# The first four tiles' position and type rows from one-hot products on TensorE, and the set-up spread over the first tiles

### What does this kernel compute?

```python
# token embedding
x = word_emb[input_ids] + type_emb[token_type_ids] + pos_emb[position_ids]
h = layernorm(x, eps=1e-12) * gamma + beta
# attention: L=16, N=128, C=192, 12 heads of 16, over the axis of 16
qkv = layernorm(h) @ in_proj_weight.T + in_proj_bias
attn = softmax(normalize(q) @ normalize(k).T * exp(min(logit_scale, log 100)))
h = h + ((attn @ v) * head_scale) @ out_w.T + out_b
# second layer: 16 x 128 tokens, 3 causal heads of 64, gated top 2 of 3
h = h + moe_attention(layernorm(h)) @ Wp + bp
```

### Which lines change?

The position and type rows of tiles 0 to 3 are no longer gathered. Their ids are loaded along the free axis, copied to all partitions, and compared with the partition's number; the resulting one-hot matrices are multiplied with the position and type tables on TensorE, and the gathered word rows are added to the same PSUM bank by a product with the identity. VectorE reads the rows of these tiles from PSUM. The word gathers of tiles 0 to 3 are issued first, and the position-type gathers begin with tile 4. Clearing of padded buffers goes from VectorE's start to ScalarE (activations of a broadcast column), other set-up is spread between the steps of the first tiles, dummy products on TensorE (`keep_warm`) are placed at other points, and the steps stand in new orders on every engine. In the steady part the same steps are in the loop, with the cut between its rounds at another point.

```diff
+        pF = [psS[:, 0, 0:C], psS[:, 1, 0:C], psD[:, 0:C], psT[:, 1, 0:C]]
 sync:
             sp.dma_start(ids_w[:], word_ids).then_inc(s_ids, 16)
-            sp.dma_start(ids_p[:], pos_ids).then_inc(s_idx, 16)
-            sp.dma_start(type_row[:], type_emb.rearrange("a c -> (a c)").unsqueeze(0)).then_inc(s_rows, 16)
+            sp.dma_start(row_p[:], pos_rows[0:NF * P].partition_broadcast(P)).then_inc(s_prow, 16)
+            sp.dma_start(row_t[:], type_rows[0:NF * P].partition_broadcast(NTYPE)).then_inc(s_trow, 16)
+            sp.dma_start(type_tab[:], type_emb).then_inc(s_trow, 16)
...
+            sp.wait_ge(s_tb, 1)
+            sp.dma_start(pos_type_d.rearrange("(a p) c -> p a c", a=2), pos_type[:]).then_inc(s_ptd, 16)
 gpsimd:
             pool.wait_ge(s_ids, 16)
-            gather(0)
-            pool.wait_ge(s_idx, 32)
-            rows_of(pos_0[:], pos_emb, ids_p, 0, s_pt[0])
-            rows_of(type_0[:], type_emb, ids_t, 0, s_pt[0])
-            gather(1)
-
-            gather(2)
+            for t in range(NF):
+                gather(t)
...
             def word_ahead(t, b):
-                if 0 < t < T - 4:
-                    gather(t + 4)
+                if t < T - NF:
+                    gather(t + NF)
             def rows_ahead(t, b):
-                if 0 < t < T - 2:
+                if NF - 2 <= t < T - 2:
                     gather_pt(t + 2)
-            def first_ahead():
-                gather_pt(1)
-                gather(3)
-                gather_pt(2)
-                gather(4)
...
             def filling():
+                word_ahead(0, 0)
+                first_deviation()
                 word_ahead(1, 1)
                 word_ahead(2, 0)
-                first_deviation()
-                first_ahead()
                 deviations(0, 0)
                 third_deviation()
-                rows_ahead(1, 1)
+                word_ahead(3, 1)
                 deviations(1, 1)
+                word_ahead(4, 0)
+                squares(0, 0)
+                rows_ahead(2, 0)
...
 scalar:
+            def clear(to, n):
+                return act.activation(to, const_col[:, 0:1].broadcast_to([P, n]), ACT.Copy)
+            for b in range(2):
+                clear(qks[b][:].rearrange("p h x -> p (h x)").bitcast(F32), 4 * D * H)
+                clear(nmx[b][:].bitcast(F32), P // 2).then_inc(s_zq, 1)
+            clear(mm_sel[:].rearrange("p j n -> p (j n)").bitcast(F32), J * P // 2).then_inc(s_zs, 1)
...
 vector:
+            dve.wait_ge(s_prow, 16)
+            dve.tensor_scalar(hot_p[:], row_p[:], own_row[:, 0:1], None, ALU.is_equal).then_inc(s_hot, 1)
+            dve.wait_ge(s_trow, 32)
+            dve.tensor_scalar(hot_t[:], row_t[:], own_row[0:NTYPE, 0:1], None, ALU.is_equal).then_inc(s_hot, 1)
...
             def filling():
-                first_rows()
-                early_setup()
+                zero_weights()
                 embed_stats(0, 0)
                 centre(0, 0)
+                embed_stats(1, 1)
+                ones_columns()
                 centre_w()
                 normalise(0, 0)
                 stats2(0, 0)
-                embed_stats(1, 1)
                 centre(1, 1)
+                early_setup()
+                tables()
                 normalise2(0, 0)
...
 tensor:
             keep_warm(psT[:, 0, :], 20)
+            def first_rows(t):
+                at = slice(t * P, (t + 1) * P)
+                pe.matmul(pF[t], hot_p[:, at], pos_tab[:], start=True, stop=False)
+                pe.matmul(pF[t], hot_t[:, at], type_tab[:], start=False, stop=False)
+                pe.wait_ge(s_word[t], 16)
+                pe.matmul(pF[t], ident[:], word[:, t, :], start=False, stop=True).then_inc(s_fp, 1)
+            first_rows(0)
+            first_rows(1)
...
+            first_rows(2)
+            first_rows(3)
...
-            keep_warm(psT[:, 0, :], 40)
+            keep_warm(psT[:, 0, :], 8)
+            keep_warm(psT[:, 0, :], 5, 4 * P)
...
             def filling():
                 x_transpose(0, 0)
+                keep_warm(psT[:, 0, :], 2, 4 * P)
                 qkv_wide(0, 0)
                 qkv_narrow(0, 0)
+                keep_warm(psT[:, 0, :], 3, 4 * P)
                 x_transpose(1, 1)
+                keep_warm(psT[:, 0, :], 2, 4 * P)
                 qkv_wide(1, 1)
                 qkv_narrow(1, 1)
+                keep_warm(psT[:, 0, :], 15, 4 * P)
+                transposes(0, 0, 0)
+                keep_warm(psT[:, 0, :], 2, 4 * P)
+                scores(0, 0, 0)
                 x_transpose(2, 0)
+                transposes(0, 0, 1)
                 qkv_wide(2, 0)
-                transposes(0, 0, 0)
                 qkv_narrow(2, 0)
...
```

More of the change, by code:

```diff
@@ L63, in block_kernel @@
     NV = 6
+    NF = 4
+    NTYPE = type_emb.shape[0]
     ctx = ExitStack()
@@ L83, in block_kernel @@
         ids_c = sb("ids_c", [P, T], I32)
-        pos_0 = sb("pos_0", [P, C])
-        type_0 = sb("type_0", [P, C])
+        row_p = sb("row_p", [P, NF * P], I32)
+        row_t = sb("row_t", [NTYPE, NF * P], I32)
+        hot_p = sb("hot_p", [P, NF * P])
+        hot_t = sb("hot_t", [NTYPE, NF * P])
+        own_row = sb("own_row", [P, 1])
+        const_col = sb("const_col", [P, 2])
+        type_tab = sb("type_tab", [NTYPE, C])
         pos_tab = sb("pos_tab", [P, C])
@@ L151, in block_kernel @@
         nmt = two("nmt", [P, P], F16)
-        vaug = [sb(f"vaug{i}", [P, H, SLOT]) for i in range(NV)]
+        vaug = sb("vaug", [P, NV, H, SLOT])
         et = two("et", [P, J, 2, P])
@@ L172, in block_kernel @@
         s_zero = sem("weights_zeroed")
+        s_zc = sem("constants_set")
+        s_zm = sem("mask_rows_zeroed")
+        s_zs = sem("selectors_zeroed")
+        s_cc = sem("constant_columns")
+        s_zq = sem("mask_columns_zeroed")
+        s_prow = sem("position_rows_loaded")
+        s_trow = sem("type_rows_loaded")
+        s_io = sem("partition_numbers")
+        s_hot = sem("first_ids_compared")
+        s_fp = sem("first_position_type_products")
+        s_wl = sem("last_weight_row_loaded")
+        s_va = sem("value_ones")
         s_win = sem("w_in_loaded")
@@ L582, in filling @@
                 squares(4, 0)
-                rows_ahead(6, 0)
-                deviations(6, 0)
+                deviations(5, 1)
+                rows_ahead(7, 1)
+                word_ahead(7, 1)
+                word_ahead(8, 0)
                 unit_lo(3, 1)
                 squares(5, 1)
-            def stages(s, b):
[L589 to L593, removed]
-            def draining():
[L596 to L602, removed]
+                deviations(6, 0)
+                rows_ahead(8, 0)
+                causal_mask()
+                unit_lo(4, 0)
+                squares(6, 0)
+                deviations(7, 1)
+                unit_lo(5, 1)
+                squares(7, 1)
+                deviations(8, 0)
+            def stages(s, b):
+                rows_ahead(s + 1, 1 - b)
+                word_ahead(s + 1, 1 - b)
+                unit_lo(s - 2, b)
+                squares(s, b)
+                deviations(s + 1, 1 - b)
+            def draining():
                 unit_lo(13, 1)
@@ L660, in _, with fill_one, temperatures @@
             act.dma_start(beta_b[:], beta.partition_broadcast(P)).then_inc(s_misc, 16)
+            act.dma_start(ids_t[:], type_ids).then_inc(s_idx, 16)
             act.dma_start(lscale[:], logit_scale.rearrange("h a b -> (h a b)").partition_broadcast(P)).then_inc(s_misc, 16)
[L663 to L667, removed]
+            act.wait_ge(s_cc, 1)
+            def clear(to, n):
+                return act.activation(to, const_col[:, 0:1].broadcast_to([P, n]), ACT.Copy)
+            def fill_one(to, n):
+                return act.activation(to, const_col[:, 1:2].broadcast_to([P, n]), ACT.Copy)
+            for b in range(2):
+                clear(qks[b][:].rearrange("p h x -> p (h x)").bitcast(F32), 4 * D * H)
+                clear(nmx[b][:].bitcast(F32), P // 2).then_inc(s_zq, 1)
+            clear(mm_sel[:].rearrange("p j n -> p (j n)").bitcast(F32), J * P // 2).then_inc(s_zs, 1)
+            act.activation(vaug[:].rearrange("p i h x -> p (i h) x")[:, :, DA:SLOT],
+                           const_col[:, 0:1].unsqueeze(2).broadcast_to([P, NV * H, SLOT - DA]), ACT.Copy).then_inc(s_va, 1)
+            fill_one(vaug[:].rearrange("p i h x -> p (i h) x")[:, :, D:DA].rearrange("p k o -> p (k o)"), NV * H).then_inc(s_va, 1)
+            for b in range(2):
+                fill_one(oa[b][:, C:C + 1], 1)
+                clear(oa[b][:, C + 1:2 * P], 2 * P - C - 1)
+                fill_one(p_xn[b][:, :, C:C + 1].rearrange("p a o -> p (a o)"), 2)
+                for a in range(2):
+                    m = clear(p_xn[b][:, a, C + 1:2 * P], 2 * P - C - 1)
+                m.then_inc(s_va, 1)
+            def temperatures():
+                act.wait_ge(s_qsc, 1)
+                act.wait_ge(s_sb, 2)
```

(240 more changed lines are left out.)

168 lines of the change are left out of this document (75 added, 93 removed).

### What did one profiled run look like?

The page is one execution under the profiler, slowest core; times in us unless marked ns, Lnnn a source line. Parts: engine busy times, 40 slices in busy tenths (PEclk is TensorE's granted clock), DMA queues, the critical chain, the costliest instruction groups (busy, mean ns, idle before and its releaser), DMA issues.

```text
span 248.3 us, 6405 instructions
## 1 busy us (share of the span) xinstructions
PE 214.0 (86%) x2120; PEld 149.2 (60%) x2120; DVE 190.2 (77%) x618; ACT 154.1 (62%) x439; POOL 127.6 (51%) x160
## 2 busy tenths in 40 slices
PE   4916785999999999999999888796999994999983
PEld 4703343555666666666666554445999992677662
DVE  7845869899798999999998756129689688778861
ACT  0200355677988988898988886302776777575520
POOL 6789887565676777554442145015346333422420
PEclk9975559569999999999999999999999999999999
DMA  3664022111211222110000000100000000021111
GB/s 77 206 142 76 3 51 32 16 34 18 50 34 33 37 46 50 34 36 17 18 5 15 18 17 18 34 17 0 0 3 1 3 0 1 0 66 33 36 62 63
DMA packets 11435, 8.72 MB, mean 35 GB/s; under 512 B 3143, under 2 KB 10987, under 8 KB 11404
## 3 DMA queue, kind: packets, MB, share of 16 engines
q0 software_dynamic: 3024, 3.25, 7.1%
q1 hardware_dynamic: 7388, 4.58, 6.7%
q10 hardware_dynamic: 992, 0.51, 0.8%
HBM read 4.98 MB, written 1.77 MB: 27 GB/s over the span
## 4 chain that ended last, share of the span: by engine, by line
PE 47%; POOL 16%; DVE 14%; ACT 10%; issue 9%; DMA 4%; POOLq 0%; ACTq 0%; DVEq 0%
PE psB L1632 6%; PE psS L1697 5%; PE psT L1919 4%; PE psS L1643 4%; POOL word L433 3%; PE psT L1660 3%; PE psD L1674 3%; POOL qks L548 3%; ACT qks L710 3%; PE psS L1999 2%; PE psAC L1617 2%; POOL word L443 2%; POOL et L646 2%; PE psT L1661 2%; DVE nmx L1182 2%
## 5 line engine op out<-in xcount | busy, mean ns | idle before, releaser
L1182 DVE TENSOR_REDUCE nmx<-psS 128x4 f16<-128x512 f32 x48 | 32.9, 685 | 5.1 <-PE psS L1643 5.0
L548 POOL TENSOR_TENSOR qks<-unit,qks 128x384 f16<-128x384 f32 x16 | 14.8, 925 | 35.5 <-ACT qks L710 35.5
L725 ACT ACTIVATE et<-psT 128x512 f32<-128x512 f32 x48 | 28.7, 598 | 3.5 <-PE psT L1661 2.6
L715 ACT ACTIVATE qkt<-psB 128x512 f16<-128x512 f16 x48 | 28.8, 600 | 3.0 <-PE psB L1632 2.7
L443 POOL DMA_INDIRECT word<-pos_type_d,ids_c x15 | 24.5, 1636 | 3.4 <-issue 3.1
L1617 PE MATMUL psAC<-wi_f,xt 128*128 128x288 f32 x64 | 24.0, 506 | 1.4 <-ACT xt L676 1.4
L646 POOL TENSOR_TENSOR et<-et,p_fc 128x768 f32<-128x768 f32 x8 | 11.8, 1469 | 20.6 <-DVE p_fc L1522 20.6
L1632 PE MATMUL psB<-ident_h,qks 128*128 128x128 f16 x192 | 19.8, 228 | 2.2 <-POOL qks L548 1.3
L1674 PE MATMUL psD<-et,vaug 128*32 128x128 f32 x384 | 18.4, 290 | 0.1
L433 POOL DMA_INDIRECT word<-in_word_emb,ids_w x16 | 16.3, 1021 | 4.2 <-issue 3.2
L1660 PE MATMUL psT<-nmt,mm_lhs 64*128 64x128 f16 x192 | 17.1, 225 | 1.1 <-ACT et L725 0.6
(11 more groups left out here) (221 smaller groups left out, 599.0 us busy)
## 6 DMA issues: line engine op xcount, KB each, us to landing
hb<-h1t SPq DMA_DIRECT2D x16, 96.0 KB
out<-sq SPq DMA_DIRECT2D x8, 192.0 KB, 2.0
wi_f<-in_w_in SPq DMA_DIRECT2D x1, 288.0 KB
word<-in_word_emb,ids_w POOLq DMA_INDIRECT x16, 3.1
word<-pos_type_d,ids_c POOLq DMA_INDIRECT x15, 3.7
pos_type_d<-pos_type ACTq DMA_DIRECT2D x1, 192.0 KB, 3.2
w_f<-in_w_qk SPq DMA_DIRECT2D x1, 192.0 KB
wi_r<-in_w_in SPq DMA_DIRECT2D x2, 70.9 KB
```

The lines of the kernel that those rows point to most:

```text
L715: act.activation(qkt[b][:, g, :, :].rearrange("p a n -> p (a n)"), trb, ACT.Copy).then_inc(s_qkt, 1)
L725: act.activation(et[b][:, 2 * g:2 * g + 2, :, :].rearrange("q j p c -> q p j c"), psT[:, :, 0:2 * P].rearrange("q p (j c) -> q p j c", j=2 ...
L1182: dve.tensor_reduce(dst, psS[:, :, 0:2 * P].rearrange("q p (j c) -> q p j c", j=2), AX.X, ALU.max, negate=True).then_inc(s_mx, 1)
```

### How long did it take before?

| | |
|---|---|
| time, median of 3 runs | 251.57 us (251.2 to 252.24) |
| profiled execution | 250.04 us, span on the core 248.3 us |
| PE (TensorE) busy | 214.0 us, 86% |
| DVE (VectorE) busy | 190.2 us, 77% |
| ACT (ScalarE) busy | 154.1 us, 62% |
| POOL (GpSimd) busy | 127.6 us, 51% |
| mean granted TensorE clock | 0.938 |

### Faster or slower?

Run time went up by 0.91%.

| | before | after |
|---|---|---|
| time, median (5 runs each) | 251.55 us (251.15 to 252.24) | 253.69 us (253.01 to 255.15) |
| ratio after to before, 95% interval | | 1.0091 [1.0053, 1.0129] |
| profiled execution, time and span | 250.04, 248.3 us | 255.15, 252.4 us |
| first transpose of tile 0 | 20.29 us | 25.97 us |
| residual of tile 0 / of tile 15 (layer 1 ends) | 63.6 / 160.9 us | 66.4 / 164.0 us |

The change made the kernel 0.9% slower. Medians are of all runs of a kernel, ratios leave disturbed runs out, so the two need not agree to the last tenth.

A forecast was written before the change was run, and what follows sets the result against it. The prediction took the start as pipeline fill and later tiles as bound by TensorE (busy 7.07 of 7.2 us). Its terms, -6 - 3 + 1 = -8, took 251.6 to 243.5 us, range 239.0 to 249.0.

The forecast's parts named there:

- fit into idle time: In the fill: products of the first rows, clearing on ScalarE and set-up fit into idle time; no size given.
- The term of -6 us: Start of the fill: GpSimd, with fewer gathers, ends near 13.5 instead of 19.6 us; first transpose 6 us earlier.
- The term of -3 us: Tiles 1 to 5: freer GpSimd and a granted clock partly held up by added dummy products, together 3 us.
- The term of +1 us: No place named: queues in new orders give back about 1 us.
- The way to the other side that was named: Tiles 0 to 2: 15 dummies of 6.2 us and others delay them, clock still falls; 252.5 us, slower 0.07.

### Why was the prediction wrong?

The prediction was 243.5 us, from 251.6: first transpose 6 us earlier, 3 us more in the fill, 1 us given back by the new orders. Measured were 253.69 us, slower by 0.9% [0.5%, 1.3%].

**The main cause of the slowdown** is the one-hot products themselves, in TensorE's queue ahead of the first tile. Making the rows of four tiles takes TensorE 10.6 us at 1.2 GHz, and with the last weight row's product, the type row's product and the dummies behind them it is busy from 8.60 us until the first transpose at 25.97, which was at 20.29 before. With the position and type products left out, all else as changed, the first transpose came at 20.15 us and the kernel took 247.78 us: 5.8 us at the start became 5.9 us at the end by the medians (5.4 by the ratios).

**The step that failed** is the sentence that the products of the first rows, the clearing and the set-up "fit into idle time". The idle 7.21 us ahead of the first transpose was read as room on TensorE, and the products were given no length. They could have been priced from the trace of before, by its f32 product of the type row, 384 columns:

```profile
5.42 1.64 PE L1594 MATMUL psB<-type_row,one_row 1*128 1x384 f32 x2
```

By it, three f32 products of 192 columns for each of four tiles come to 9.8 us (an estimate, 12 times 0.82), more than the idle time. Nor was their start given a time: they began at 8.60 us, when the loaded ids had been compared, only 5.6 us ahead of the 14.2 us that were forecast for the transpose. The Trainium skill ("FP8 and Floating Point Precision", TensorE Precision Notes) says that a true f32 product takes four passes through the array. Here an f32 product took longer than that alone would make it: f16 dummies of 512 columns stood 0.43 us apart, by which four passes of 192 columns would take 0.64 us (an estimate), and the f32 products of 192 columns stood 0.93 us apart.

**The term of -6 us**, a first transpose at 14.2 us since GpSimd has fewer gathers ahead of its deviations, failed too, and not by the products alone. GpSimd's part of it was sound: in the kernel after it waited for VectorE's statistics (2.70 and 3.58 us of idle time) rather than for gathers. But freeing an engine moved the wait to the next one. VectorE centres the weights before it normalises tile 0, and that waits for another product. Even with the position and type products left out the centring began at 14.21 us, the rows were ready at 18.5, and the transpose came at 20.15 behind the dummies: 0.1 us earlier than in the kernel before, not 6.

**The term of -3 us**, for the fill behind the first transpose, held in size: the fill gave back 2.9 us (5.7 late at the first transpose, 2.8 at the first residual), and 3.6 us with the position and type products left out. Its mechanism, a clock held up by the added dummies, is shown in part: the granted clock was 1.00 from about 28 to 48 us, where before it had been 0.50 until 36 and from 44 to 52. Without the dummies between the steps of tiles 0 and 1 the kernel took 256.76 us, 3.1 us more, but only 1.0 us of that was there at the first residual. What the freer GpSimd gave by itself wasn't separated. Against the gain stood a loss that the sum doesn't have: one VectorE addition of 2.49 us instead of 0.56, with TensorE waiting 1.72 us behind it. What it cost at the end wasn't measured.

**The term of +1 us** for queues in new orders is about 0.3 up to the end of the first layer: 2.8 us late at the first residual, 3.1 at the last.

**The way to the other side that was named**, dummies that hold back tiles 0 to 2 while the clock still falls, happened in small part only. The 13 dummies just ahead of the first transpose held it back by 1.7 us (25.97 against the rows that VectorE had ready at 24.25); without them the kernel took 252.98 us, by the ratios 0.7% less than with them, with intervals that overlap. The 15 dummies that the branch was priced by took 3.41 us, not 6.2, as the clock was up by then, and ended 0.8 us before the rows behind them were ready. Slower was right for that branch, its main reason not.

So the sum with the measured terms is +5.7 - 2.9 + 0.3 = +3.1 us at the end of layer 1, in the profiled executions. The medians differ by 2.1: the profiled execution before, 250.04 us, was shorter than any of the five timed ones, and the one after the longest of its five. Open is whether the products would pay at 2.4 GHz: with TensorE kept busy ahead of them the clock rose, then fell again by the end of two short waits (0.85 and 0.69 us), and the kernel took 253.09 us.

### What carries over to other kernels?

Idle time on an engine is room only for work whose length has been written beside it, at the clock that this stretch grants: here 7.2 us of idle time met 10.6 us of products. When a bound is taken off one engine, look in written order at what the same step waits for on each of the others; the gain ends at the next of them. Where later tiles are bound by an engine that the start has to fill, time won or lost at the first tile can reach the end almost whole, as the 5.8 us of the products did; what else changes in the fill is a term of its own, as the 2.9 us given back here.

### What did the runs show of the hardware?

TensorE stayed at 1.2 GHz through uninterrupted work: in the kernel with dummies ahead of the products the granted clock was 0.50 from 12 to 24 us with TensorE busy for 4.00 of every 4 us, after two waits of 0.85 and 0.69 us. The Trainium skill ("TensorE: Matmul & The Clock Gate", The HAM clock gate) names 1.2 GHz as the level of an idle array and 2.4 GHz as that of a sustained busy one. This stretch doesn't agree, and the measurement decides: a busy PE row doesn't tell the clock. Compare the length of one and the same instruction.

The same VectorE addition of 128 x 768 f16 (the mask rows) took 0.56 us in the kernel before and 2.49 us in the kernel after, where it started at 43.80 us amid two elementwise operations of GpSimd (43.56 to 45.87 us). The Trainium skill ("SBUF — State Buffer", Who interferes with whom) says that a VectorE instruction with two SBUF inputs contends with a GpSimd instruction that reads SBUF. The traces agree: in the changed kernel without the dummies between the steps of tiles 0 and 1 the addition started at 45.23 us, while GpSimd was idle (45.11 to 46.29 us), and took 0.56 us. In the runs without the products and without the dummies before tile 0 it took 2.49 us too, so it isn't what sets those apart from the changed kernel.
